# Macaron block: the second early table of the first expert part is drawn at token tile 11 and holds 15 expert tiles

## The edit

The second piece of the table is drawn in the step t = 11 instead of t = 9, holds the expert tiles 5 to 14 instead of 5 to 10, and its rows may be read when the scatters of token tiles 0 to 10 have landed (before: 0 to 8). The third piece holds tiles 15 to 38 instead of 11 to 38. `join` stays at 9, and the second mixture of experts is as it was.

```diff
-        spent = ffn_phase(nc, k, "f1", start=0, certain=[(6, 5), (9, 11)], join=9, x_in=tile_in, loads=loads)
+        spent = ffn_phase(nc, k, "f1", start=0, certain=[(6, 5), (11, 15)], join=9, x_in=tile_in, loads=loads)
```

## The program it belongs to

```python
x = L0_attn_x
x = x + 0.5 * _L0_ffn_ref(_layernorm(x, axis=-1), ...)
x = x + _L0_attn_ref(_layernorm(x, axis=-1), ...)
x = x + 0.5 * _L0_ffn_ref(_layernorm(x, axis=-1), ...)

def _L0_ffn_ref(x, rw1, rb1, rw2, rb2, we1, be1, we2, be2):
    B, T, D, E, H, K = (2, 256, 128, 8, 512, 2)
    logits = jax.nn.silu(xt @ rw1 + rb1) @ rw2 + rb2
    _, idx = jax.lax.top_k(logits, K)          # two of eight experts for each token
    ...
    w = jax.nn.softmax(jnp.where(mask, logits, -jnp.inf), axis=1)
    h = jax.nn.silu(jnp.einsum('nd,edh->enh', xt, we1) + be1[:, None, :])
    eo = jnp.einsum('enh,ehd->end', h, we2) + be2[:, None, :]
    y = xt + jnp.einsum('ne,end->nd', w, eo)
```

## Baseline

| what | value |
|---|---|
| median of three runs | 1901.18 us |
| the profiled execution | 1903.72 us, span 1902.0 us |
| TensorE busy over the span | 88% |
| VectorE, ScalarE, GpSimd busy | 80%, 56%, 51% |
| TensorE busy from 150 to 200 us | 44.27 of 50 us |
| TensorE busy from 200 to 250 us | 35.00 of 50 us |
| last scatter of the first part starts | 219.4 us |
| the load of the rows of expert tile 11 is issued | 222.65 us |

### Its profile

How to read it: one execution, slowest core, us unless ns; L and a number is a source line. 1 busy time by engine, 2 the same in 40 slices (tenths; PEclk the granted TensorE clock), 3 DMA queues, 4 the chain that set the end, 5 groups by cost and what they waited for, 6 DMA issues and landing times. The chain is left out here.

```text
span 1902.0 us, 36568 instructions
## 1 busy us (share of the span) xinstructions
PE 1681.5 (88%) x12528; PEld 1369.5 (72%) x12528; DVE 1515.9 (80%) x4379; ACT 1072.7 (56%) x1939; POOL 976.7 (51%) x1012
## 2 busy tenths in 40 slices
PE   4459699985999999999999999999999967999990
PEld 3347477774788888888888888888888745787870
DVE  7869697765787898888889889888888637888884
ACT  2237477764556556565565655656556425777770
POOL 6868511016554465556557556555653323766661
PEclk9999899997999999999999999999999967999995
DMA  8665577641000010001001001000100004777658
GB/s 240 208 246 199 181 263 260 235 162 20 10 11 8 8 22 19 11 20 20 12 17 23 15 13 21 18 13 18 21 13 10 13 12 170 239 245 246 235 182 277
DMA packets 90513, 188.16 MB, mean 99 GB/s; under 512 B 14893, under 2 KB 52442, under 8 KB 79322
## 3 DMA queue, kind: packets, MB, share of 16 engines
q1 hardware_dynamic: 43434, 126.93, 19.7%
q0 software_dynamic: 33840, 46.17, 9.2%
q10 hardware_dynamic: 13056, 12.72, 2.0%
HBM read 131.08 MB, written 54.69 MB: 98 GB/s over the span
## 5 line engine op out<-in xcount | busy, mean ns | idle before, releaser
L570 ACT ACTIVATE f_hid<-f_up_ps,f_w 128x512 f32<-128x512 f32 x312 | 214.5, 688 | 139.7 <-PE f_up_ps L436 130.7
L1704 POOL TENSOR_TENSOR at_sc<-at_sc 128x512 f32<-128x512 f32 x128 | 199.9, 1562 | 149.5 <-DVE at_qk L1800 144.9
L1808 DVE TENSOR_TENSOR at_sc<-at_s_ps,mask 128x384 f32<-128x384 f32 x512 | 251.4, 548 | 0.1
L1800 DVE SCALAR_TENSOR_TENSOR at_qk<-at_exps,at_relus 128x512 f32<-128x512 f32 x256 | 173.4, 688 | 82.2 <-ACT at_relus L1606 82.2
L996 DVE TENSOR_TENSOR f_hid_lo<-f_hid,f_hid_hi 128x512 fp32r<-128x512 f32 x312 | 209.6, 688 | 15.7 <-ACT f_hid_hi L577 5.7
L2116 POOL DMA_INDIRECT x<-finished_rows,slot x120 | 196.8, 1640 | 32.3 <-issue 29.2
L705 POOL DMA_INDIRECT expert_rows<-f_rows_out,f_dest x156 | 164.9, 1057 | 80.6 <-DVE f_rows_out L1024 42.1
L1670 ACT ACTIVATE raw<-at_num_ps 128x512 f32<-128x512 f32 x128 | 76.3, 596 | 208.3 <-PE at_num_ps L1466 208.3
L687 POOL DMA_INDIRECT sent_rows<-f_xn,slot x144 | 148.9, 1034 | 68.4 <-issue 41.5
L1426 PE MATMUL at_s_ps<-at_qk 64*128 64x256 f32 x1024 | 170.8, 410 | 6.4 <-DVE at_sc L1808 6.0
L1605 ACT ACTIVATE at_exps<-at_proj_ps 128x512 f32<-128x512 f32 x253 | 152.4, 602 | 38.0 <-PE at_proj_ps L1404 29.8
(11 more groups left out here) (350 smaller groups left out, 4705.6 us busy)
## 6 DMA issues: line engine op xcount, KB each, us to landing
f_w<-split_weights SPq DMA_DIRECT2D x78, 1028.0 KB, 5.4
f_got<-sent_rows SPq DMA_DIRECT2D x78, 264.0 KB, 5.1
finished_rows<-f_rows_out POOLq DMA_DIRECT2D x39, 256.0 KB, 2.7
split_weights<-f_split SPq DMA_DIRECT2D x8, 1024.0 KB, 4.7
sent_rows<-f_pads ACTq DMA_DIRECT2D x16, 264.0 KB
x<-in_L_attn_x SPq DMA_DIRECT2D x16, 256.0 KB, 5.2
raw<-in_L_ffn_we SPq DMA_DIRECT2D x16, 256.0 KB, 5.7
out_x<-x ACTq DMA_DIRECT2D x16, 256.0 KB, 4.5
```

Source lines behind the costliest of these rows:

```text
L570: A(hid[:, c, :], up_bank(n)[:, :], ACT.Silu, bias=w[:, i % RING_W, 4 * HID + c:4 * HID + c + 1].bitcast(FP32)).then_inc(s_silu, 1)
L1704: g.tensor_tensor(sc[:, n % RING_SC, :, 3, :], sc[:, n % RING_SC, :, 1, :], sc[:, n % RING_SC, :, 2, :], ALU.add).then_inc(s_sum, 1)
L1800: stt(full, exps[:, p % 2, :], 1.0, relus[:, p % 2, :], ALU.min, ALU.add).then_inc(s_phi, 1)
L1808: last = tt(flat(sc[:, (n // 2) % RING_SC, 2 * (n % 2) + half, 0:3, :]), s_ps[2 * (n % 2) + half][:, 0:3 * P], flat(mask[:, :, :]), ALU.mult)
```

## Timing with the edit

Faster: a run takes 0.58% less time than it did.

The kernel with the change takes 1889.71 us (median of four runs, 1886.94 to 1890.18) against 1900.83 us before (four runs, 1899.36 to 1901.64): 11.1 us less, a ratio of 0.9942 with a 95% interval of 0.9924 to 0.9959. The profiled execution took 1890.11 us (span 1888.4), that of before 1903.72 (span 1902.0).

A forecast was written before the change was run, and what follows sets the result against it. TensorE was taken to set the end, standing still when its next expert tile's rows are not back from DRAM. About 15 us from the closed gap less 8 for the new wait gave 7 us faster: 1894 us, range 1887 to 1900.

The forecast's parts named there:

- That the gap closes, and what it is worth: End of routing, 210 to 230 us: four more tiles in hand remove TensorE's idle gap, worth about 15 us.
- That the last scatters land before TensorE asks for tile 15: End of routing: with tiles 11 to 14 in the second piece, the last scatters land before tile 15 is wanted.
- The low clock behind a gap: TensorE behind the end-of-routing gap: 4.6 us of work ran at a clock of 0.52, costing about 2 us more.
- That the later draw puts a wait in front of tile 5: Step 12: tile 5 needs token tile 10's scatters, a stall of some 6.5 us plus 1 to 2 at lower clock.
- the median 5.8 us to landing: Load of tile 5's rows: taken to land a median 5.8 us after issue, so rows there at about 165.5 us.
- The second term: Token tile 10's last scatter: estimated to start about 3.5 us earlier than 160.73 us, at 157.
- That drawing the table in step 9 held the scatters up: Routing, step 9: the draw made the step 14.6 us long and held tile 9's scatters until 139.10 us.
- That the new wait does not come back at the end: End of routing: GpSimd has a backlog and goes on during tile 5's stall, so that stall does not return.
- The strongest way to the other side: Step 12: scatters do not move, load takes 10.0 us, stall 15 us: about 1906 us; chance of slower 0.08.
- The size: Whole kernel: 15 us gained less 8 lost, 7 us faster, at 1894 us.

## Review

### Why the prediction was right, and which term it had too large

**The main cause.** At the end of the routing TensorE had run out of expert tiles whose rows it was allowed to read, and stood still for 13.17 us until the last token tile's rows were sent and read back. With the second piece of the table four tiles longer it has work until those rows are there: the wait in front of tile 11 falls to 0.56 us, and the first expert part ends 15.1 us earlier (409.2 against 424.3 us). The four tiles alone, drawn as early as before, gave the whole gain (1884.95 us against 1900.45 before on that chip); the late draw with the old six tiles left the kernel at 1897.2 us with a gap of 6.24 us; one extra tile instead of four took 8.1 us off and left a gap of 5.69 us.

**That the gap closes, and what it is worth: right.** It was put at about 15 us, 13.2 of idle time and about 2 of matmuls at the low clock. From tile 10 to tile 11 the kernel now takes 12.6 us less, and from there to the end of the part 4.3 us less, of which 2.0 are the clock and 1.4 are shorter later waits on rows, which were not in the sum; 0.9 was not traced. That the last scatters land before TensorE asks for tile 15, the first tile that needs them, held too: the last one started at 214.57 us and that tile's load was issued at 236.64.

**The low clock behind a gap: right.** The four transposes behind the gap, in which TensorE had stood idle for 13.17 us, took 1.11 us together before, and 0.60 to 0.66 us where TensorE had been at work; the granted clock was 0.52 from 220 to 230 us, close to half speed, the lower of two levels, and is 1.00 there now. The Trainium skill, page "TensorE: Matmul & The Clock Gate", section "What's actually happening", says that "the default state is throttled, and activity releases the throttle", with 1.2 and 2.4 GHz as the two levels; the nearly doubled time of the same four matmuls agrees.

**That the later draw puts a wait in front of tile 5: right in kind, too large.** The prediction had a stall of 6.5 us there and 1 to 2 us at a lower clock behind it, with the rows there at 165.5 us. They were there at 160.9, and TensorE, which asked at 159.2, waited 1.72 us; behind it the four transposes took 0.66 us, so nothing came of the lower clock. Two terms made the wait too long. The step that failed is "the median 5.8 us to landing": the load was issued at 158.21 us and TensorE went on at 160.89, 2.7 us later, the minimum of that row and not its median. In front of tile 11 before it had been the same 2.7 us (issued at 222.65, used at 225.38), so the trace of before held the better number; the loads that ended the long stalls in the experiments took 2.6 to 2.7 us too. The likely reason stands in SyncE's queue. The kernel issues the weights of a piece's first tile (1028 KB) before it waits for the scatters, so the load of these rows (264 KB) came 11.35 us behind its weights; before the change the loads of tiles 5 to 10 came 1.1 to 1.4 us behind theirs and took 5.5 to 6.5 us. No run changes that order alone, so this cause is not shown. The second term is the scatters: the last one of token tile 10 started at 154.90 us, not at the estimated 157. The load followed 3.3 us behind it, against 2 to 3 estimated.

GpSimd's and SyncE's timelines after, the first scatter of token tile 9 and the last of token tile 10, and the loads of tile 5's weights and rows:

```profile
133.17 1.09 POOL L687 DMA_INDIRECT sent_rows<-f_xn,slot  x1 [0.20 <-issue]
...
154.90 0.96 POOL L687 DMA_INDIRECT sent_rows<-f_xn,slot  x1 [0.30 <-issue]
```

```profile
146.86 0.33 SPq L323 DMA_DIRECT2D f_w<-split_weights  x1
158.21 0.33 SPq L316 DMA_DIRECT2D f_got<-sent_rows  x1
```

**That drawing the table in step 9 held the scatters up: right.** With the draw in step 11 the first scatter of token tile 9 started at 133.17 us instead of 139.10, and the last one of token tile 10 at 154.90 instead of 160.73, 5.8 us earlier. On TensorE the long step moves along with the draw: tile 3 follows tile 2 after 8.95 us instead of 14.63, and tile 5 follows tile 4 after 16.94 us instead of 10.37. From tile 2 to tile 5 that is 39.85 us against 35.86. Of these 4.0 us 1.72 are the wait on rows, and 2.1 are a longer wait on VectorE at the start of the draw, 2.40 us where it had been 0.27, which the sum did not have; with the late draw of the old six tiles it was 2.39. In this execution tile 2 starts 1.95 us earlier, so tile 5 comes 2.0 us later. TensorE's waits on VectorE, before in step 9 and then after in step 11:

```profile
122.52 0.63 PE L372 MATMUL f_up_ps<-ident,f_xn 128*128 128x128 f32 x4 [0.27 <-DVE f_counts L907]
```

```profile
143.48 0.63 PE L372 MATMUL f_up_ps<-ident,f_xn 128*128 128x128 f32 x4 [2.40 <-DVE f_counts L907]
```

**That the new wait does not come back at the end: right at the size that it had.** The last scatter of the part started at 214.6 us, 4.8 us earlier than before. A longer wait does come back: drawn one token tile later still, with 17 tiles, TensorE stood 18.17 us in front of tile 5, GpSimd then stood idle 7.79 + 5.46 + 1.54 us on VectorE, and the last scatter started at 228.7 us, 9.3 us later than before. What a wait of the forecast 6.5 us would do was not run.

**The strongest way to the other side** was a load of 10 us behind scatters that do not move, for about 1906 us. That did not happen, but its shape is real: drawn one token tile later, with 17 tiles, the wait in front of tile 5 was 18.17 us and the kernel took 1900.45 us, as much as before the change.

**The size.** 7 us were forecast and 11.1 measured. At the end of the first part it is 15.1 us in the traces, 1.5 of them a head start that the profiled execution of the changed kernel had ahead of either draw (the rows of tile 1 were transposed at 111.99 us, before at 113.46). The later draw cost 3.3 us from tile 1 to tile 10 and not 8, and 1.4 us of later waits went that were not counted. The traces differ by more than the medians, 13.6 us, because the profiled execution of before (1903.72 us) lay 2.9 us above its median. What follows the first part took 1473.7 to 1479.2 us in the five traces that ran at a mean clock of 0.961 to 0.966, with no order in it by the change; a difference of one or two microseconds there is not explained by it.

### What to carry to other kernels

When a producer on one engine trails the consumer, the slack to look for is how much allowed work the consumer has in hand when it catches up: here each tile in hand was 6.4 us of work, and four of them, 25.6 us, took 15.5 us off the time, about what the gap of 13.17 us and the 2.0 us of low clock behind it had cost. The same knob has an opposite edge, since a later release point makes the first consumer wait for more; read both ends from the timeline, the last producer's start against the first consumer's demand, before moving it. A load that a stalled engine waits for should be priced by the loads that ended such stalls (2.6 to 2.7 us here), not by the median of loads in a busy stretch (5.8 us).

### What the runs showed of the hardware that was not expected

Scatters come at a steady pace when GpSimd has a backlog: most take 0.96 us with 0.30 us between them, so the eight of a token tile take some 10 us, about as long as a step of the routing. Before the change that pace was the same from 100 to 110 us, with the DMA engines 0.90 busy, and from 210 to 220 us, with 0.21, so it is not the DMA engines that set it. The Trainium skill, page "DMA: Bandwidth & Descriptors", section "SWDGE vs HWDGE vs iDMA", says that for DMAs issued from GpSimd software computes the descriptors; a pace that does not follow the load of the DMA engines agrees.

With a pace like that, it matters whether GpSimd has a backlog when the table is drawn. In step 9 it had none: before the change it stood idle 2.48 + 3.00 = 5.5 us on VectorE behind that draw, and with the draw in step 11 its two waits there are 0.35 + 1.27 = 1.6 us. Two waits ahead of these, 3.98 + 0.58 us before and 2.09 + 0.64 after, stand in all six kernels (2.7 to 4.6 us together) and do not follow the draw. GpSimd's waits on VectorE in its timeline, before and then after:

```profile
120.90 1.12 POOL L658 TENSOR_TENSOR f_rstd<-f_var_eps,minus_half 128x4 f32<-128x4 f32 x1 [3.98 <-DVE f_var_eps L730]
122.59 1.03 POOL L687 DMA_INDIRECT sent_rows<-f_xn,slot  x1 [0.58 <-DVE slot L800]
...
135.05 1.04 POOL L658 TENSOR_TENSOR f_rstd<-f_var_eps,minus_half 128x4 f32<-128x4 f32 x1 [2.48 <-DVE f_var_eps L730]
```

```profile
119.40 1.05 POOL L658 TENSOR_TENSOR f_rstd<-f_var_eps,minus_half 128x4 f32<-128x4 f32 x1 [2.09 <-DVE f_var_eps L730]
121.10 1.21 POOL L687 DMA_INDIRECT sent_rows<-f_xn,slot  x1 [0.64 <-DVE slot L800]
...
156.82 1.05 POOL L658 TENSOR_TENSOR f_rstd<-f_var_eps,minus_half 128x4 f32<-128x4 f32 x1 [0.35 <-DVE f_var_eps L730]
159.14 1.23 POOL L687 DMA_INDIRECT sent_rows<-f_xn,slot  x1 [1.27 <-DVE slot L800]
```

So the last scatter started at 214.6 us with the change and at 215.8 with the late draw of the old six tiles, but at 217.7 to 219.4 in the three kernels that draw at tile 9. (Drawn at tile 12 with 17 tiles it started at 228.7, behind the stall of 18.17 us.) With the late draw alone the rows of tile 11 were there at 221.73 us instead of 225.38, 3.7 us earlier, and the kernel ran 3.2 us faster than before. With the four tiles in the piece the end of the scatters no longer stands in the way, 22 us ahead of the first load that needs them, and nothing shows this gain any more: the kernel that draws at tile 9 with the same tiles took 15.5 us off the time, the change 11.1.
